# End of each mamba stage interleaved with the first two feed-forward tiles, and a new plan of the scan's pieces

## The edit

The first feed-forward tile after a mamba stage is put ahead of the transposes of the normed projection, and delta is made in two halves of four tiles: one behind the tanh of tile 0, one behind the tanh of tile 1. x_low, which makes the low half of the feed-forward input, comes ahead of the norming. All eight delta products use the two acc buffers. VectorE's part of a duo is cut into five pieces instead of three, ScalarE's into two, and the pieces stand elsewhere among the tile's own operations. The norm of mamba 2 is prepared in the output stage ahead of it. PLAN moves duos: mamba 1 and 2 go from 12 to 9 each, mamba 3 from 4 to 11, each of three output stages from 6 to 7, feed-forward (1, 1) from 13 to 12, (1, 3) from 16 to 14, (2, 2) from 13 to 12.

```diff
 STAGES = [(1, 0), ("m", 0), (1, 1), ("m", 1), (1, 2), ("g", 0), ("m", 2), (2, 0), ("g", 1), (1, 3), ("m", 3), (2, 1), ("g", 2), (2, 2), ("g", 3), (2, 3)]
 
-NEXT = {("m", 0): (1, 1), ("m", 1): (1, 2), (1, 2): ("g", 0), ("m", 2): (2, 0), (2, 0): ("g", 1), ("g", 1): (1, 3), ("m", 3): (2, 1), (2, 1): ("g", 2), (2, 2): ("g", 3)}
+NEXT = {("m", 0): (1, 1), ("m", 1): (1, 2), (1, 2): ("g", 0), ("g", 0): ("m", 2), ("m", 2): (2, 0), (2, 0): ("g", 1), ("g", 1): (1, 3), ("m", 3): (2, 1), (2, 1): ("g", 2), (2, 2): ("g", 3)}
...
-    (1, 1): (0, [0, 1, 1, 1, 1, 1, 1, 1, 1, 1, 1, 1, 1, 1]),
-    ("m", 1): (1, [2, 1, 1, 1, 1, 1, 1, 1], [1, 1]),
-    (1, 2): (1, [1, 1, 1, 1, 1, 1, 1, 1, 1, 1, 1, 1, 0, 0]),
-    ("g", 0): (1, [0, 1, 1, 1, 1, 1, 0, 0]),
-    ("m", 2): (1, [2, 1, 1, 1, 1, 1, 1, 1], [1, 1]),
-    (2, 0): (1, [1, 1, 1, 1, 1, 1, 1, 1, 1, 1, 1, 1, 1, 0]),
-    ("g", 1): (1, [0, 1, 1, 1, 1, 1, 0, 0]),
-    (1, 3): (2, [1, 1, 1, 1, 1, 1, 1, 1, 1, 1, 1, 1, 1, 1]),
-    ("m", 3): (1, [1, 0, 1, 0, 1, 0, 0, 0], [0, 0]),
+    (1, 1): (0, [0, 1, 1, 1, 1, 1, 1, 1, 1, 1, 1, 1, 0, 1]),
+    ("m", 1): (1, [1, 1, 1, 1, 1, 1, 0, 0], [1, 1]),
+    (1, 2): (0, [0, 1, 1, 1, 1, 1, 1, 1, 1, 1, 1, 1, 1, 1]),
+    ("g", 0): (1, [0, 1, 1, 1, 1, 1, 0, 1]),
+    ("m", 2): (1, [1, 1, 1, 1, 1, 1, 0, 0], [1, 1]),
+    (2, 0): (0, [0, 2, 1, 1, 1, 1, 1, 1, 1, 1, 1, 1, 1, 1]),
+    ("g", 1): (1, [0, 1, 1, 1, 1, 1, 0, 1]),
+    (1, 3): (1, [1, 1, 1, 1, 1, 1, 1, 1, 1, 1, 1, 1, 0, 1]),
+    ("m", 3): (1, [2, 2, 1, 1, 1, 1, 0, 0], [1, 1]),
     (2, 1): (0, [0, 1, 1, 1, 1, 1, 1, 1, 1, 1, 1, 1, 1, 1]),
-    ("g", 2): (1, [0, 1, 1, 1, 1, 1, 0, 0]),
-    (2, 2): (1, [1, 1, 1, 1, 1, 1, 1, 1, 1, 1, 1, 1, 0, 0]),
+    ("g", 2): (1, [0, 1, 1, 1, 1, 1, 0, 1]),
+    (2, 2): (1, [1, 1, 1, 1, 1, 1, 1, 1, 1, 1, 0, 0, 0, 1]),
...
-        dt_p = [wi[1]] + [[g[:, 0, :], g[:, 1, :]] for g in gu] + [wi[0]]
+        dt_p = [wi[1], wi[0]] * 2
...
-            def decay():
+            def decay(s):
 
                 d = decayed[0]
                 c, p, jj, h = place(d)
-                if p == 0 and h == 0:
+                if s == 0 and p == 0 and h == 0:
                     act.wait_ge(mx_s, DT * c + 2 * jj + 2)
-                for s in range(2):
-                    if d:
-                        act.wait_ge(scan_s, 2 * d + s - 1)
-                    for i in range(QN):
-                        ins = nc.scalar.activation(dA[s][:, i, :], delta2[:, c % 2, 2 * jj + s, :], ACT.Exp,
-                                                   scale=a_sb[:, p, 2 * jj + s, QN * h + i:QN * h + i + 1])
-                    ins.then_inc(dA_s, 1)
-                decayed[0] += 1
-                load_bc()
+                if d:
+                    act.wait_ge(scan_s, 2 * d + s - 1)
+                for i in range(QN):
+                    ins = nc.scalar.activation(dA[s][:, i, :], delta2[:, c % 2, 2 * jj + s, :], ACT.Exp,
+                                               scale=a_sb[:, p, 2 * jj + s, QN * h + i:QN * h + i + 1])
+                ins.then_inc(dA_s, 1)
+                if s:
+                    decayed[0] += 1
+                    load_bc()
...
                 def half(n):
-                    duos(min(tiles[n], 1))
+
+                    if tiles[n]:
+                        decay(0)
                     tanh(n // 2, n % 2)
+                    if tiles[n]:
+                        decay(1)
                     duos(max(tiles[n] - 1, 0))
 
                 if f == 0:
@@ -626,13 +635,16 @@
                 duos(before)
                 for n in range(IT):
                     half(n)
+                    if n < 2 and (layer, c) in TAIL:
+                        finish_mamba(TAIL[layer, c], n)
...
                     for j in range(DT + 1):
+                        if j < DT and tiles[j]:
+                            decay(0)
                         if j < DT:
                             conv_in(j)
-                            duos(tiles[j])
+                        if j < DT and tiles[j]:
+                            decay(1)
                         if j == NORM_AT + 2:
                             normed(nxt)
                         if j:
                             conv_out(j - 1)
+                        if j < DT and tiles[j]:
+                            duos(tiles[j] - 1)
...
                     for j in range(DT // 2):
                         y_init(j)
-                    normed(nxt)
+                transposed(nxt)
+                if not by_pe(c):
                     for j in range(DT // 2, DT):
                         y_init(j)
-                transposed(nxt)
-                act.wait_ge(sT_s, c + 1)
-                if c:
-                    act.wait_ge(bcst_s, 16 * c)
-                    act.wait_ge(wdt_s, DT * c)
-                nc.scalar.activation(ssmT[:], acc[0][0:SSM, 0:T], ACT.Copy).then_inc(ssmT_s, 1)
                 duos(behind[1])
-                for j in range(DT):
+
+            def finish_mamba(c, half):
+
+
+                if half == 0:
+                    act.wait_ge(sT_s, c + 1)
+                    if c:
+                        act.wait_ge(bcst_s, 16 * c)
+                        act.wait_ge(wdt_s, DT * c)
+                    nc.scalar.activation(ssmT[:], acc[0][0:SSM, 0:T], ACT.Copy).then_inc(ssmT_s, 1)
+                for j in range(4 * half, 4 * half + 4):
                     act.wait_ge(wdt_s, DT * c + j // 2 * 2 + 2)
                     nc.scalar.activation(delta2[:, c % 2, j, :], dt_p[j // 2][j % 2], ACT.Softplus, bias=dtb_sb[:, j:j + 1]).then_inc(mx_s, 1)
-                stored[0] += 1
-                load_bc()
+                if half:
+                    stored[0] += 1
+                    load_bc()
...
-            def scan(d, s):
+            def scan(d, s, i):
 
                 c, p, jj, h = place(d)
                 j = 2 * jj + s
                 lo = 2 * QN * p + QN * h
-                if s == 0:
+                if s == 0 and i == 0:
                     dve.wait_ge(w_s, d + 1)
                     if d:
                         dve.wait_ge(z_s, d)
@@ -807,11 +831,12 @@
                         dve.wait_ge(carry_s, carried(c))
                     if keeps(c) and d % PER_CHUNK:
                         dve.wait_ge(carry_s, carried(c) + d % PER_CHUNK)
-                dve.wait_ge(dA_s, 2 * d + s + 1)
-                for i in range(QN):
-                    init = carry[:, j, lo + i:lo + i + 1] if c % PER_BATCH else 0.0
-                    ins = nc.vector.tensor_tensor_scan(st[:, s, i, :], dA[s][:, i, :], wbuf[:, 2 * h + s, i, :], init, ALU.mult, ALU.add)
-                ins.then_inc(scan_s, 1)
+                if i == 0:
+                    dve.wait_ge(dA_s, 2 * d + s + 1)
+                init = carry[:, j, lo + i:lo + i + 1] if c % PER_BATCH else 0.0
+                ins = nc.vector.tensor_tensor_scan(st[:, s, i, :], dA[s][:, i, :], wbuf[:, 2 * h + s, i, :], init, ALU.mult, ALU.add)
+                if i == QN - 1:
+                    ins.then_inc(scan_s, 1)
...
-                    parts(min(3 * tiles[n], 1))
-                    a_part(n // 2, n % 2)
-                    parts(min(3 * tiles[n], 1))
-                    h_part(n // 2, n % 2)
-                    parts(max(3 * tiles[n] - 2, 0))
+                    it, s = divmod(n, 2)
+                    parts(min(DUO * tiles[n], 1))
+                    a_part(it, s)
+                    h_part(it, s)
+                    parts(max(DUO * tiles[n] - 1, 0))
...
+                tail = DUO * behind[0]
+                parts(min(tail, 2))
...
+                parts(min(max(tail - 2, 0), 2))
+                x_low(*nxt)
+                parts(max(tail - 4, 0))
...
-                x_low(*nxt)
...
                 last = IT // 2 - 1
-                for s in range(2):
-                    if (layer, c) in TAIL:
-                        pe.wait_ge(mx_s, DT * TAIL[layer, c] + 4 + 2 * s)
-                    gate_up(0, s, 1)
+                gate_up(0, 0, 1)
+                if (layer, c) in TAIL:
+                    deltas(TAIL[layer, c], 0)
+                gate_up(0, 1, 1)
+                if (layer, c) in TAIL:
+                    deltas(TAIL[layer, c], 1)
...
                 transposes(nxt)
-                pe.wait_ge(sn_s, 3 * TT * (c + 1))
-                for tt in range(TT):
-                    ins = nc.tensor.transpose(acc[0][0:SSM, tt * P:(tt + 1) * P], ssm[:, tt, :], ident[:])
-                ins.then_inc(sT_s, 1)
-                pe.wait_ge(ssmT_s, c + 1)
-                for j in range(DT):
-                    if j == 2:
-                        pe.wait_ge(xlo_s, TT * (ffn_index(*nxt) + 1))
+
+            def deltas(c, half):
+
+
+                if half == 0:
+                    pe.wait_ge(sn_s, 3 * TT * (c + 1))
+                    for tt in range(TT):
+                        ins = nc.tensor.transpose(acc[0][0:SSM, tt * P:(tt + 1) * P], ssm[:, tt, :], ident[:])
+                    ins.then_inc(sT_s, 1)
```

(64 more changed lines are left out.)

## The computation

```python
x = x + 0.5 * ffn(layernorm(x))
x = x + mamba(layernorm(x))
x = x + 0.5 * ffn(layernorm(x))
# ffn: I = 1792, int4 weights with group scales, dequantized
#   (silu(x @ Wg.T) * (x @ Wu.T)) @ Wd.T
# mamba: D = 1024, N = 16, K = 4, R = 32
#   u, gate = split(x @ W_in.T);  u = silu(causal_conv(u, K) + b)
#   dt, B, C = rmsnorm of the three parts of u @ Wx.T
#   delta = softplus(dt @ Wdt.T + dt_bias)
#   state = exp(delta * A) * state + delta * u * B    (per token, D x N)
#   y = (state . C + u * D) * silu(gate);  return y @ W_out.T
```

## Where the time went without the edit

| what | value |
|---|---|
| median of 3 runs | 1017.48 us (1014.26 to 1018.43) |
| the profiled execution's own time | 1014.49 us |
| its span in the profile | 1012.7 us |
| TensorE matmul busy | 834.4 us (82%) |
| VectorE busy | 705.4 us (70%) |
| GpSimd busy | 674.7 us (67%) |
| ScalarE busy | 417.7 us (41%) |
| mean granted TensorE clock | 0.901 |
| TensorE waits for the layer norm's output (L1058) | 49.6 us, 8 times |
| TensorE waits for h at the down product (L1099) | 28.0 us, 37 times |
| TensorE waits for the normed projection (L1198) | 13.3 us, 3 times |

### Its profile

One profiled execution on the slowest core, in us unless ns is written; L12 is line 12 of the kernel. 1 busy time (PEld: TensorE's weight loads), 2 busy tenths in 40 slices (PEclk: granted clock), 3 DMA queues, 4 the chain that ended last, 5 costly groups with the idle time before them and its releaser, 6 DMA issues. The chain is left out here.

```text
span 1012.7 us, 12711 instructions
## 1 busy us (share of the span) xinstructions
PE 834.4 (82%) x4296; PEld 579.1 (57%) x4296; DVE 705.4 (70%) x1298; ACT 417.7 (41%) x1010; POOL 674.7 (67%) x450
## 2 busy tenths in 40 slices
PE   3897799858389986856997879959899787999798
PEld 2665676537356653654655546638666545666565
DVE  5872648859678886776987879954399878972212
ACT  5421654437454342656443344426554424431100
POOL 3210049979979986796999959974399986970000
PEclk9998779959669998986999889969799897999899
DMA  9984220105110033421012411004111250004000
GB/s 311 330 268 172 81 85 1 43 18 159 33 42 31 12 114 94 128 80 44 1 43 73 129 48 42 1 14 143 54 42 42 62 167 1 1 1 146 1 1 21
DMA packets 45377, 78.02 MB, mean 77 GB/s; under 512 B 4448, under 2 KB 19040, under 8 KB 45312
## 3 DMA queue, kind: packets, MB, share of 16 engines
q1 hardware_dynamic: 40704, 60.43, 19.2%
q10 hardware_dynamic: 4608, 16.78, 4.9%
HBM read 72.87 MB, written 4.33 MB: 76 GB/s over the span
## 5 line engine op out<-in xcount | busy, mean ns | idle before, releaser
L401 POOL TENSOR_TENSOR scanbuf<-u,scanbuf 128x1024 f32<-128x1024 f32 x128 | 301.5, 2356 | 75.2 <-DVE st L813 57.7
L558 ACT ACTIVATE dA<-delta,a_sb 128x256 f32<-128x256 f32 x512 | 221.3, 468 | 227.0 <-DVE st L813 226.8
L1099 PE MATMUL acc<-wd,hT_f 128*128 128x512 f32 x448 | 221.6, 621 | 28.4 <-DVE hT_f L900 28.0
L813 DVE TENSOR_TENSOR_SCAN st<-dA,carry,scanbuf 128x256 f32<-128x256 f32 x256 | 176.6, 741 | 28.0 <-ACT dA L558 14.8
L1085 PE MATMUL gu<-xT_f,wg 128*128 128x256 f16 x1344 | 177.1, 285 | 21.8 <-DVE xT_f L790 8.1
L813 DVE TENSOR_TENSOR_SCAN st<-dA,scanbuf 128x256 f32<-128x256 f32 x256 | 160.7, 680 | 49.1 <-ACT dA L558 30.2
L1085 PEld LDWEIGHTS gu<-xT_f,wg 128*128 128x128 f16 x1344 | 136.1, 102 | 97.0 <-issue 69.7
L1085 PE MATMUL gu<-xT_f,wu 128*128 128x256 f16 x1344 | 171.5, 279 | 0.0
L419 POOL TENSOR_TENSOR y<-y,scanbuf 128x512 f32<-128x512 f32 x128 | 162.4, 1269 | 10.9
L412 POOL TENSOR_TENSOR scanbuf<-scanbuf 128x512 f32<-128x512 f32 x128 | 162.3, 1268 | 11.1 <-DVE scanbuf L825 11.1
L825 DVE TENSOR_TENSOR scanbuf<-st,scanbuf 128x1024 f32<-128x1024 f32 x128 | 155.4, 1214 | 1.4
(11 more groups left out here) (87 smaller groups left out, 666.0 us busy)
## 6 DMA issues: line engine op xcount, KB each, us to landing
stream<-in_wstream SPq DMA_DIRECT2D x96, 256.0 KB, 2.7
scanbuf<-bc_scratch ACTq DMA_DIRECT2D x32, 512.0 KB, 4.5
stream<-diag_scratch SPq DMA_DIRECT2D x24, 256.0 KB, 2.6
scanbuf<-in_gate_q SPq DMA_DIRECT2D x6, 512.0 KB, 5.6
scanbuf<-in_gate_s SPq DMA_DIRECT2D x6, 512.0 KB, 6.7
scanbuf<-in_up_q SPq DMA_DIRECT2D x6, 512.0 KB, 7.3
scanbuf<-in_up_s SPq DMA_DIRECT2D x6, 512.0 KB, 8.3
y<-in_down_q SPq DMA_DIRECT2D x12, 256.0 KB, 4.5
```

The lines of the kernel that those rows point to most:

```text
L401: nc.gpsimd.tensor_tensor(wbuf[:, 2 * h:2 * h + 2, :, :], u2[:, c % 2, 2 * jj:2 * jj + 2, :].unsqueeze(2).to_broadcast([P, 2, QN, T]), bcr ...
L558: ins = nc.scalar.activation(dA[s][:, i, :], delta2[:, c % 2, 2 * jj + s, :], ACT.Exp, scale=a_sb[:, p, 2 * jj + s, QN * h + i:QN * h + i ...
L813: ins = nc.vector.tensor_tensor_scan(st[:, s, i, :], dA[s][:, i, :], wbuf[:, 2 * h + s, i, :], init, ALU.mult, ALU.add)
L1099: ins = nc.tensor.matmul(acc[tt][:, :], hT[:, s, tt * P:(tt + 1) * P], tile(wd, it * 2 + s), start=starts, stop=ends)
```

## A guess before measuring

No single limit, but GpSimd was taken as closest, its idle time round mamba 3 as the gain. Moved duos 19 us, interleaving 8, early norm 3, less table loads 7 and late delta 4: 19 us gained, 998 us forecast, range 984 to 1012.

## Timing with the edit

Run time went down by 0.66%.

The changed kernel takes 1010.13 us (median of six runs, 1006.50 to 1011.08) against 1016.77 us before in the same comparison: ratio 0.9934, 95% interval 0.9916 to 0.9952. That is 6.6 us faster, on the side that was forecast, but a third of the 19 us. The profiled execution took 1010.13 us, its span is 1008.4 us.

A forecast was written before the change was run, and what follows sets the result against it.

The forecast's parts named there:

- the 19 us: Whole kernel: the predicted total gain, summed as 19 + 8 + 3 - 7 - 4 = 19 us.
- comes closest: From the first mamba stage's end to the last duo: GpSimd is nearest to the limit, each duo costing it 4.89 us.
- mamba 3's growth: Mamba 3: seven more duos, 34 us of GpSimd, lengthen it by about 15 us, its chain leaving some 20 us free.
- What the other stages lose: Stages other than mamba 3: they get 34 us shorter in all by the moved duos.
- the term of 34 - 15 = 19 us: Moved duos: other stages lose 34 us, mamba 3 grows by about 15 us; net about 19 us gained.
- the interleaving: Four boundaries: first feed-forward tile runs in the wait for the normed projection, delta in halves; 2 us saved each, 8 us.
- the early norm of mamba 2: Norm of mamba 2 made early: 3 us gained.
- table loads: Each boundary: two more loads, 8 x 1.28 = 10 us in all, some hidden; 7 us charged as loss.
- chunks that open at the head of a stage: Stage heads where a chunk opens: delta comes later, a loss of 2 us twice, 4 us in the sum.
- The wait of 5.95 us for the decays: Each boundary: the scans stood 5.95 us for the decays, behind the softplus block.

## Review

### Why the prediction was right in its sign and wrong in its size

**The outcome.** Faster was forecast, and the kernel is 6.6 us faster (1010.13 against 1016.77 us, ratio 0.9934, 0.9916 to 0.9952). The time lies inside 984 to 1012 us, close to its upper end; the gain is a third of the 19 us that the sum gave.

**The main cause.** The change moves seven pieces of scan work (duos) out of other stages into mamba 3, where GpSimd was half idle. The prediction priced each at the 4.89 us that GpSimd spends on it, and a duo isn't worth that anywhere. So the move was worth 2.8 us and not 19: the new plan alone, on the kernel before (with ScalarE's later decays of a slice behind the convolution's output, as the plan needs), took 1013.32 against 1016.09 us. In its trace, read in stretches from the last tile of one feed-forward stage to the third tile of the next and from there to the last tile, a duo gives 2.9 us where it is taken from mamba 1 (five fewer: 101.2 to 86.9 us) and nothing in the last feed-forward stage with duos (two fewer: 47.0 to 47.7 us); one more costs nothing in the stretches with output stages 1 and 2, and 2.6 us in mamba 3 (seven more: 77.2 to 95.7 us). Gains and costs nearly cancel.

**The step that failed: GpSimd "comes closest" to the limit, so that its 4.89 us price each duo.** GpSimd's busy share was read rightly (67.47 of 70 us), but not what stands right below it. The 70 us window reaches 17 us past the end of the feed-forward stage, and shows TensorE busy 59.60 of 70 us (85%); in the eleven tiles alone it is busy 47.90 of 51.81 us (92%). TensorE needs 47.7 us for eleven tiles in the stage without a duo, and the stretches with duos took 47.0 to 53.5 us, so at most 6 us a stage can be had by taking duos away. With GpSimd's first add of every duo cut from 1.27 to 0.22 us (the kernel then leaves out most of that add), GpSimd lost 130 us of work and the kernel 29.4 us (987.26 against 1016.69 us). Two feed-forward stretches fell to 47 us, one of them with TensorE busy 46.87; three with a duo in every tile stopped at 49.4 to 50.2 us, one of them with VectorE busy 49.08 of 50.20.

In the mamba stages 96.2 of 101.2 us stayed round mamba 1 under that lighter GpSimd. Under it the new plan was again worth nothing (987.71 against 987.26 us), the stretch round mamba 3 still grew by 16.5 us, and a slice of mamba 3 with one duo took 4.49 us either way. So GpSimd's time is not what a duo costs there. That the slices' own chain over ScalarE, VectorE and TensorE sets it is argued, not shown. TensorE's clock may have a part in it: its mean granted clock round mamba 3 went from 0.80 to 0.77 with the new plan, and its busy time from 62.89 to 67.95 us for the same matmuls. Most of GpSimd's idle time, then, wasn't a reserve of the kernel; it was one engine waiting for others.

**The size of mamba 3's growth** was put at 15 us of 34; it was 18.5 us with the plan alone. A slice (one of the eight tiles of a mamba stage) grows by about 1 us with one duo (3.34 to 4.01 or 4.49 us), and to 8.52 us with two. The largest single piece was not foreseen: the two short GpSimd operations of the next stage's layer norm wait behind the duos in GpSimd's queue, so that one slice goes from 5.65 to 10.90 us; with the lighter GpSimd it took 6.04 us. By the Trainium skill, "PSUM — Partial Sum Buffer", section Engine vs sequencer instructions, the queues of ScalarE, VectorE and GpSimd are strict FIFO. The trace agrees: VectorE's statistics were ready at 693.81 us, GpSimd took up the norm's power at 699.15 us, behind its adds.

**What the other stages lose** was put at 34 us. Up to the end of feed-forward (1, 3) the plan alone saved 21.3 us (661.4 to 640.1 us), and behind mamba 3 nothing: the stage with two fewer duos was at TensorE's time already. So the term of 34 - 15 = 19 us measured 21.3 - 18.5 = 2.8 us.

**The rest of the change** was put at nothing in sum: 8 us for the interleaving and 3 us for the early norm of mamba 2, less 7 us for table loads and 4 us for chunks that open at the head of a stage. It was worth about 4 us, the difference between the changed kernel's 6.6 us and the plan's 2.8 us, so more than half of the measured gain comes from terms that were to cancel.

**The boundaries.** The interleaving, the table loads and the opening chunks were put at a loss of 3 us in all. With delta made whole ahead of the first tile the changed kernel took 1012.32 us (ratio 0.9963, 0.9947 to 0.9979, against 0.9916 to 0.9952), so making delta in two halves is worth some 2 us, at the edge of the noise. In one trace of each, the two boundaries without an opening chunk gain 1.1 and 2.7 us; the two with one lose 3.2 and 4.0 us, more than the 2 us each of the prediction, because B and C are loaded behind the second half, and the first scan, which waits for them, stands ahead of the second tile's products (VectorE idle 13.83 us). These four stretches lose 3.3 us together, so the 2 us come from elsewhere in the trace, where no run separates them. The wait of 5.95 us for the decays, which was taken for each boundary, was that of mamba 2's; at the end of mamba 3 in the kernel before, VectorE waited 12.33 us for the first tile's tanh. The table loads were counted and timed rightly, eight more of 1.28 us each; how much of them the kernel pays, put at 7 us, no run shows. The Trainium skill, "ScalarE: Activation LUTs", section What ACT_TABLE_LOAD costs, gives about 1283 ns, which the trace shows, and about 1380 ns of drain besides, which it doesn't: the next ACTIVATE starts 1.30 us behind the start of the load (455.60 to 456.90 us). The measurement decides.

**The early norm of mamba 2** was put at 3 us. From output 0 to the third tile of (2, 0) the changed kernel with delta whole took 123.8 us, the new plan alone 128.4 us. The 4.6 us hold the early norm, x_low's new place and the new orders, which no run separates.

**The tile's new order** was not in the sum, and alone it had no effect on the time: 1015.77 against 1016.09 us, ratio 0.9999. It makes a feed-forward tile with a duo 0.28 us dearer for VectorE (4.77 against 4.49 us), but before, such a stage ran its first tiles at 4.49 us and then waited for GpSimd at 4.88 us; VectorE's waits for GpSimd fell from 25.5 to 7.1 us. With the old order put back the changed kernel took 1012.05 us (ratio 0.9952 to 0.9976). Whether the new one is worth 2 us there or nothing stays open: the two intervals meet, and in the trace part of the difference arises ahead of the first tile with a duo, where both kernels run the same instructions.

### What to carry to other kernels

GpSimd's busy share of 96% named the first limit, not the price of removing work: look for the second limit in the same stretch (here TensorE's 47.7 us, and in a stage with a duo in every tile VectorE's 49.1 us, under 51 to 53.5 us) before the removed work is priced at the busiest engine's time. Take the busy shares from a window inside one stage. Price moved work at both ends, by what a stretch with and without it takes. An engine's idle time in a stage may be its wait for that stage's own chain, and when it is filled, look for short operations of the chain (a norm's power and product) in the same queue.

### What the runs showed that had not been expected

- Same instructions in another order cost VectorE 0.28 us a tile. Before, a product stood behind every two scans; the two took 1.19 us from the first start to the product's (1.30 us where a carried state comes in), and the next scan started 0.32 us behind the product: 4.49 to 4.55 us a tile. In the new order the second product follows the first, on whose result it waits, 0.44 us behind it (in the changed kernel at 730.82 and 731.26 us), and a tile takes 4.77 to 4.83 us. No single instruction shows it; the page's sum does, 705.4 to 723.4 us busy.
- Taking 130 us of work from the engine that looked nearest to the limit gave 29.4 us.
